# Selecting the first attention operands part by part in a two-layer transformer kernel

### What is the reference?

```python
x = x + xattn0(layernorm(x), ctx, key_mask)      # 16 heads of 8; q and k are layer-normed per head
x = x + ffn0(layernorm(x))                       # self-attention, then 8 experts, top 2, relu
x = x + xattn1(layernorm(x), ctx, ctx, mask)     # mask by query and key
x = x + ffn1(layernorm(x))                       # 8 experts, top 1, gelu
# each attention: softmax(q @ k.T) @ v, 16 heads of 8 dimensions
```

### Which lines change?

For each attention, the first four pieces are selected by a new function. It goes through a list of (part, first piece, end, fills): it waits for that one part, selects it for all pairs of the pieces, and issues the fills of that step. Only the first matmul into a bank has `start` set; the columns of a bank stay open until the last part is in. The key mask is added with the high part. Fills are changed too: one more before the transposed tokens of the first norm, one more before the head variances of the keys, five fewer before attention 0, five fewer before attention 1, four fewer before attention 2; the new function issues 2, 2 and 3 of its own. A wait for the rest of the queries ahead of attention 1 is gone.

```diff
-FRONT_FILLS = (8, 1, 2, 0, 2, 0, 0, 0, 0, 5, 6, 0)
+FRONT_FILLS = (8, 1, 2, 1, 3, 0, 0, 0, 0, 5, 1, 0)
-NORM_FILLS = ((9, 3, 5), (10, 0), (3, 9, 2, 6), (1,))
+NORM_FILLS = ((9, 3, 0), (10, 0), (3, 9, 2, 2), (1,))
...
+            def build_by_part(i, steps, bank):
+
+                a = A[i]
+                opened = set()
+                for s, first, end, fills in steps:
+                    kq = PIECES[i][first][0]
+                    pe.wait_ge((a.hi_ready, a.mid_ready, a.parts_ready)[s][kq], 1)
+                    count = a.per_bank if kq == 0 else HU // 2
+                    masked = a.mask == "key" and kq == 0
+                    for c in range(count):
+                        for n in range(first, end):
+                            _, u, b, at = PIECES[i][n]
+                            rows = slice(QUAD * u, QUAD * (u + 1))
+                            pair = u * HU // 2 + c + (0 if kq else b * a.per_bank)
+                            last = mm(piece_bank(i, n)[:, c, :], select[kq][rows, s, pair, :], parts[i][kq][rows, s, :],
+                                      start=at not in opened, stop=s == PARTS - 1, skip_group_check=True)
+                            opened.add(at)
+                            if s == 0 and masked:
+                                mm(piece_bank(i, n)[:, c, :], mask_rows[QUAD * u:QUAD * u + 1, :],
+                                   key_rows[QUAD * u:QUAD * u + 1, :], start=False, stop=False, skip_group_check=True)
+                            if s == PARTS - 1 and c == count - 1:
+                                last.then_inc(a.select_ps, 1)
+                    keep_warm(fills, bank)
+
...
             def start_cross0():
-                build(0, 0, 2)
-                build(0, 2, 4)
+                build_by_part(0, ((0, 0, 2, 2), (1, 0, 2, 0), (0, 2, 4, 0), (2, 0, 2, 0), (1, 2, 4, 0), (2, 2, 4, 0)), 3)
...
             def start_self():
-                build(1, 0, 2)
-                build(1, 2, 4)
+                build_by_part(1, ((0, 0, 2, 0), (0, 2, 4, 2), (1, 0, 2, 0), (1, 2, 4, 0), (2, 0, 2, 0), (2, 2, 4, 0)), 3)
...
             def start_cross1():
-                build(2, 0, 4)
+                build_by_part(2, ((0, 0, 4, 3), (1, 0, 4, 0), (2, 0, 4, 0)), 2)
...
-            pe.wait_ge(A[1].rest_ready[1], 1)
             attention(1)
```

### Where does the old version spend its time?

One profiled execution on the slowest core, in us unless ns is written; L12 is line 12 of the kernel. 1 busy time (PEld: TensorE's weight loads), 2 busy tenths in 40 slices (PEclk: granted clock), 3 DMA queues, 4 the chain that ended last, 5 costly groups with the idle time before them and its releaser, 6 DMA issues.

```text
span 132.8 us, 3022 instructions; the slowest of 8 cores (130.7 to 132.8 us)
## 1 busy us (share of the span) xinstructions
PE 118.3 (89%) x1159; PEld 69.1 (52%) x1159; DVE 78.5 (59%) x242; ACT 75.0 (56%) x179; POOL 32.5 (24%) x70
## 2 busy tenths in 40 slices
PE   7999889968998999989798899998779999999993
PEld 2547432423332435564454489953234465799992
DVE  1303786979999134348925367364789704587720
ACT  4246686989889751347881085013445782189910
POOL 8877979990000000228000100030000000100000
PEclk9999999999999999999999999999999999999999
DMA  3899895000000000000359999700000000000000
GB/s 48 218 143 182 250 272 209 5 0 0 0 7 0 0 5 0 0 0 5 132 114 164 235 391 320 267 12 0 2 0 5 0 5 0 0 5 2 0 0 20
DMA packets 7486, 10.02 MB, mean 75 GB/s; under 512 B 680, under 2 KB 4784, under 8 KB 7472
## 3 DMA queue, kind: packets, MB, share of 16 engines
q1 hardware_dynamic: 7056, 9.44, 27.0%
q10 hardware_dynamic: 416, 0.39, 0.9%
HBM read 9.37 MB, written 0.46 MB: 74 GB/s over the span
## 4 chain that ended last, share of the span: by engine, by line
PE 55%; DVE 27%; ACT 10%; DMA 3%; issue 3%; DVEq 0%; ACTq 0%
PE PS L1017 10%; DVE mst L798 10%; PE PS L1343 9%; PE PS L1330 8%; DVE junk L794 7%; PE PS L1179 5%; DVE mst L800 4%; ACT prob L590 3%; PE PS L1072 3%; DMA pack_fold<-in_fold 3%; PE PS L1157 2%; PE PS L1117 2%; PE PS L1030 2%; PE PS L1192 2%; PE PS L1005 1%
## 5 line engine op out<-in xcount | busy, mean ns | idle before, releaser
L590 ACT ACTIVATE prob<-PS 128x512 f32<-128x512 f32 x56 | 30.2, 597 | 10.4 <-PE PS L1157 10.3
L1017 PE MATMUL PS<-warm 128*128 128x512 bf16 x99 | 28.9, 413 | 1.3 <-POOL warm L454 0.9
L798 DVE TENSOR_REDUCE mst<-PS 128x1 bf16<-128x512 f32 x32 | 20.0, 686 | 2.2 <-PE PS L1117 2.1
L436 POOL TENSOR_TENSOR rs<-mv,minus_half 128x1 f32<-128x1 f32 (+1 forms) x5 | 2.9, 578 | 72.6 <-DVE mv L720 72.6
L1179 PE MATMUL PS<-prob,Vop 128*9 128x128 f32 (+1 forms) x320 | 16.1, 316 | 0.3 <-ACT prob L590 0.2
L1017 PEld LDWEIGHTS PS<-warm 128*128 128x128 bf16 x99 | 9.9, 107 | 10.8 <-issue 3.1
L1157 PE MATMUL PS<-Qop,Kop 64*128 64x128 bf16 (+1 forms) x160 | 11.0, 239 | 2.4 <-ACT prob L590 1.2
L1343 PE MATMUL PS<-w2s,hid 128*128 128x128 f32 x96 | 12.5, 278 | 0.0
L634 ACT ACTIVATE hid<-PS,w1s 128x128 f32<-128x128 f32 x40 | 10.9, 363 | 1.6 <-PE PS L1330 1.6
L1117 PE MATMUL PS<-Kop,Qop 64*128 64x512 bf16 (+1 forms) x64 | 10.7, 355 | 1.0 <-ACT Qop L576 0.6
L899 DVE TENSOR_TENSOR hid<-hid,PS 128x256 f32<-128x256 f32 x24 | 9.7, 420 | 3.3 <-ACT hid L634 1.9
(11 more groups left out here) (212 smaller groups left out, 170.6 us busy)
## 6 DMA issues: line engine op xcount, KB each, us to landing
w1s<-in_w SPq DMA_DIRECT2D x1, 2064.0 KB, 12.0
w2s<-in_w SPq DMA_DIRECT2D x1, 2048.0 KB, 17.9
w1s<-in_w SPq DMA_DIRECT2D x1, 1032.0 KB, 10.0
w2s<-in_w SPq DMA_DIRECT2D x1, 1024.0 KB, 12.8
Kop<-kept_k SPq DMA_DIRECT2D x12, 64.0 KB
pack_middle_rows<-in_middle_rows SPq DMA_DIRECT2D x1, 584.0 KB, 11.4
pack_middle<-in_middle SPq DMA_DIRECT2D x1, 448.0 KB, 8.0
kept_k<-kparts SPq DMA_DIRECT2D x1, 384.0 KB, 2.4
```

Of the source, the lines that this page charges most:

```text
L590: S.activation(prob[:, u % 2, (2 * k + s % 2) * BANK:(2 * k + s % 2 + 1) * BANK], PS[:, score_place(i, s), :], ACT.Exp, scale=a.exp_scale) ...
L798: V.tensor_reduce(mst[:, g, b, column:column + 1], PS[:, bank, :], AX.X, ALU.max).then_inc(a.turn_done, 1)
L1017: mm(PS[:, bank, :], repeated(P), repeated(BANK), start=True, stop=True)
```

### What were the times without the change?

| what | value |
|---|---|
| time, median of 3 | 132.97 us (132.81 to 133.86) |
| profiled execution | 134.54 us |
| its span, slowest core | 132.8 us |
| TensorE busy | 118.3 us (89%) |
| VectorE busy | 78.5 us (59%) |
| ScalarE busy | 75.0 us (56%) |
| fills (L1017) | 99 matmuls, 28.9 us busy |
| chain that ended last, by engine | TensorE 55%, VectorE 27%, ScalarE 10% |

### What was predicted before the run?

Where the change acts, a serial chain was taken to bind: parts made, TensorE selects, ScalarE or VectorE moves, then VectorE's row maxima. Terms +0.4 - 0.34 - 0.65 - 0.34 = -0.9 us gave 132.1 us, range 131.2 to 133.3.

### Faster or slower?

New time over old: 0.994, so faster.

The changed kernel takes 133.07 us (median of 20), the kernel before 133.45 us (median of 20, measured together). The ratio of the undisturbed executions is 0.994, 95% interval 0.9913 to 0.9967, which is 0.8 us of 133.45. The ratio leaves out executions over 1.5% above the fastest of their kernel, or with one die over 1% longer at a lower clock, and the others are called undisturbed. The profiled execution took 132.12 us with a span of 130.3 us.

What follows compares the result with a forecast made beforehand.

Steps and rivals of the forecast that it cites:

- The added front fills were priced at 0.4 us: Front, before the head variances: TensorE is the limit, so two more fills add 0.4 us and shift all that follows.
- cross0 was given 0.34 us, bounded by ScalarE's key piece: cross0 query build: 4 of 12 matmuls remain, ScalarE's key piece runs until 19.48; query piece moves 0.34 us earlier.
- self was given 0.65 us: self: 8 of 12 key and query matmuls go ahead; builds end about 0.65 us earlier, the first maximum follows.
- cross1 was given 0.34 us: cross1: 16 of 24 matmuls go ahead of the last part, at 0.51 us for 24, so 0.34 us off.
- The dropped fills stood in waits and give nothing back: Fills removed by the change: they stood in waits, so dropping them gains no time.
- The prediction's way to the other side: Fewer fills ahead of builds: TensorE at half clock for a few microseconds, giving 134.3 us; slower by over 1%, chance 0.10.
- the 1.3 us given for self: self, in the half-clock case: the two builds and the matmuls behind them double, 1.3 us.

### Why was the prediction right in sum and wrong in steps?

The main cause of the 0.8 us is that the matmuls of the high and middle parts no longer stand behind the low part, the last one to be made. At the full clock the change brings 0.44 us in the first attention, cross0 (last query part to first move of a query piece 1.34 to 0.91 us), 0.51 us in the second, self (34.03 to 33.51 us) and 0.17 us in the third, cross1 (last query part to first move 0.89 to 0.72 us), 1.12 us together. With selection by part in self alone that stage took the same 33.51 us. Of self's 0.51 us, 0.08 us came with the fewer fills (matmuls on zeros that nobody reads) alone.

- **The added front fills were priced at 0.4 us: wrong, they cost nothing.** This step failed. It was read from the slowest core, which passed its front at 1.2 GHz (its first large matmuls took 1.91 us, 1.02 on most others), and where the chain ran through the fills; on the 7 other cores TensorE was idle for 0.28 us ahead of the head variances until ScalarE had the squares, and by starts there was room for two more fills, 0.22 us apart. The stretch from the squares of the keys to those of the queries takes 2.43 us before, after, and with the two fills taken out again. It took 2.43 us on the slowest core before as well, so a chain that runs through two fills did not mean that they cost anything there. What two more would cost on a core with such a front stays open: none of the traced cores with the added fills had one.
- **cross0 was given 0.34 us, bounded by ScalarE's key piece: mis-sized, 0.44 us.** The key piece too is built earlier, so ScalarE had moved it by the time the query piece stood (it then waited 0.21 us for TensorE), and TensorE set the gain. The 0.34 us also did not follow from its own reading: a ScalarE that is busy until 19.48 us cannot start the query piece at 19.37 us, and by that bound the gain would have been 0.23 us.
- **self was given 0.65 us: mis-sized, 0.51 us.** The first maximum came even 0.73 us earlier. But what follows hangs on the second key piece, and the key pieces start only 0.51 us earlier, so 0.22 us went back within the first four reductions (2.72 us for 2.50). The step that failed is that the rest follows the first maximum.
- **cross1 was given 0.34 us: mis-sized, 0.17 us.** The price was a share of the 0.51 us that 24 matmuls were busy, but 16 of them are busy for 0.40 us and 8 for 0.29 us: each 8 add 0.11 us, and about 0.18 us is there however many they are (an estimate from these three). So 16 fewer are worth 0.22 us, not 0.34. With one fill for three between the parts the stage took 0.67 us, which is that 0.22 us, and the three fills held back 0.05 us of it.
- **"The dropped fills stood in waits and give nothing back": nearly right at the full clock (0.08 us in self), and it missed what they do.** With the numbers of fills changed alone and nothing in place of the dropped ones the kernel took 138.38 us, 3.5% more: 43 of 48 spans of cores had a lowered clock, and the build of the queries took 1.46 us instead of 0.83 on one of them. The prediction's way to the other side, a clock that falls for lack of fills, is thus real, and it costs more than the 1.3 us given for self: 2.0 to 3.0 us on the three cores whose clock fell there. In the changed kernel it was held off by what stands in that place: TensorE was busy for 1.97 us of the two ahead of the build, against 0.65 us with fills dropped alone. That work is the matmuls of the early parts and the new function's own fills (2, 2 and 3); whether the matmuls alone would do was not measured.
- **Neither half does it alone.** Selection by part with the old fills kept, beside the function's own, took 133.84 and 134.15 us, where the kernel before took 133.34 to 133.89, and its three stages sum to 1.0 us more than before: in self the matmuls of the high part start only behind the five old fills, when the low part is already being made.

The 0.4 us that the front did not cost and the 0.2 us by which the builds brought less than forecast (0.34 + 0.65 + 0.34, against 1.12) cancel in part: the stages sum to -1.12 us where -0.9 was forecast. That is luck, and so is how near the time came to the forecast. The time moved by less than the stages, 0.8 us. In 8 of the 16 undisturbed executions of the changed kernel a core's clock fell (mean 0.987) and the time was 133.0 to 133.7 us; in the 8 others it was 131.87 to 132.2. One such fall cost 1.3 us in cross0 in the trace of before: 1.08 us from the first maximum on (36.81 us for 35.73) and 0.22 us just ahead of it. Of the kernel before, the clocks of ten undisturbed executions are known; in four a core's clock fell. Three more executions of the changed kernel, of 136.1 to 136.6 us, are not in the ratio: one or two cores fell to a mean of 0.962 to 0.975 there, while in the 14 executions of the kernel before whose clocks are known cores fell that far only in neighbouring pairs, to 0.92. The medians of all 20 executions of each differ by only 0.4 us. Whether the change makes falls more frequent or deeper stays open.

### What carries over to other kernels?

Work that waits for all of its inputs can be cut at the inputs; then it takes the place of fills, and it needs their place: put it in and take them out in one change, and look at the granted clock of every core after it. Price a term from several cores, since the slowest one may be slow for a reason of its own. Follow a gain to the next wait of the same stage before it is booked: the first maximum moved by 0.73 us and the stage by 0.51. Do not price matmuls by their share of a group's busy time; take the difference between groups of different length.

### What did the runs show of the hardware?

With five fills fewer ahead of cross0's builds, five ahead of self's and four ahead of cross1's, two more in the front and one wait ahead of self gone, the granted clock of one core fell to 0.50 for nearly 7 us after TensorE had been idle for 1.48 us. Cores 0 and 6 of the same execution, with the same instructions and the same 1.48 us, kept 1.00. In the other five executions of that kernel at most one core kept a mean of 0.999 or more. What decides it for a core and an execution is not shown; a single profile of a kernel with thin TensorE work therefore says little. A mean granted clock of 1.000 does not tell of the front: the slowest core of the kernel before has it, though its first large matmuls took 1.91 us instead of 1.02.

Also unexpected: a group of short matmuls is busy for a time that does not go to zero with their number. In cross1 24 were busy for 0.51 us, 16 for 0.40 and 8 for 0.29. Taking 16 of the 24 out of the way brought at most 0.22 us. (The ends of matmuls are modelled in the profile; the 0.22 us is read from the start of ScalarE's move, which is not.)
